# A 7x7 convolution split along x in another way: Toom-Cook at seven points over the whole image in place of two-way Karatsuba on halves

## The diff under test

The convolution along x is now four outputs from four taps, evaluated at seven points (0, 1/2, 2, -2, 1, -1, infinity), and the 7 taps are two such groups (the last point has one). A head is one step over the whole image: 13 x 4 x 3 = 156 matmuls of 392 columns, 468 in all. The input is transformed once, ahead of the q and k matmuls, on VectorE; the weights are combined on GpSimd and VectorE; ScalarE and VectorE take the seven products of a head out of PSUM and combine them. A head gives four softmax units in place of two from each half. Three more strips of windows are copied after the convolution.

```diff
-HALVES = 2
-STEPS = HALVES * NH
+NP = 7
+TILES = 15
+PN = ROWP * TILES
+XN = HP * TILES
+MN = ROWS2 * (W // 4)
+ZERO, HALF, TWO, MTWO, ONE, MONE, INF = range(NP)
+GROUPS = (2, 2, 2, 2, 2, 2, 1)
+GSCALE = (-1.0 / 2, 32.0 / 45, 1.0 / 36, -1.0 / 60, -1.0 / 3, 1.0 / 9, 1.0)
+KDVE = (MTWO, MONE, INF)
+KACT = (ZERO, HALF, TWO, ONE)
...
-UNITS = STEPS * 2
+UNITS = NH * 4
...
+    out = [("xt", ZERO), ("w", 0), ("qk", 0, 0), ("qk", 0, 1), ("w", 1)]
     prep = 0
+    for h in range(NH):
+        for k in range(NP):
+            out.append(("conv", h, k, 0))
+            if h or k:
+                out.append(("evac", h - (k == 0), (k - 1) % NP))
+            if h == 0:
+                if k + 2 < NP:
+                    out.append(("xt", k + 2))
...
+            ahead = NP * h + k + 2
+            if ahead < NP * NH:
+                out.append(("qk", *divmod(ahead, NP)))
+            if h and k < 4:
+                out.append(("soft_max", 4 * h - 4 + k))
+            if GROUPS[k] == 2:
+                out.append(("conv", h, k, 1))
+            if h == 0 and k + 2 < NP:
+                out.append(("w", k + 2))
+            if h and k < 4:
+                out.append(("soft_exp", 4 * h - 4 + k))
+            if h and 1 <= k < 5:
+                out.append(("probs", 4 * h - 5 + k))
...
+    out += [("evac", NH - 1, INF)]
+    out += [("strip", t) for t in range(1, 5)]
+    g = UNITS - 4
+    out += [("soft_max", g), ("soft_max", g + 1), ("windows", 1), ("soft_exp", g), ("probs", g), ("windows", 2), ("windows", 3),
+            ("soft_exp", g + 1), ("probs", g + 1)]
...
             def value_sum(zg):
-                e.wait_ge(al_ok, 2 * UNITS if 4 * q1 > HB else UNITS)
+                e.wait_ge(al_ok, 2 * UNITS if 4 * q1 > HB else 2 * UNITS - 4)
...
+            def weights(k):                                  # GpSimd; 10, 2, 5 and 2 operations of 392 columns
+                if k == TWO:
+                    scaled(2, dm_v(2), 4.0)
+                    added(2, slot(2), dm_v(0))
...
             def qk(h, k):                                    # TensorE
+                if h == 0:
+                    e.wait_ge(xt_ok, XT_READY[k])
                 for f in range(2):
+                    rhs = xt[:, k, :].rearrange("p (r n) -> p r n", n=TILES)[:, f:HP:2, :]
+                    last = e.matmul(qk_bank(gg)[64 * f:64 * f + 64, :], wqk[:, h, :], rhs, start=True, stop=True)
...
             def conv(h, k, part):
                 for y in range(YT):
                     for term, (wt, src) in enumerate(((wch, qkh), (wch, qkl), (wcl, qkh))):
+                        rhs = bass.AP(src, k * PN + y * TILES + part, [[NP * PN, 128], [TILES, 2], [2 * TILES, NB1], [1, NB1]])
+                        last = e.matmul(conv_bank(gg), wt[:, weight(k, part), y * 2 * NO:(y + 1) * 2 * NO], rhs,
...
+            def transform(k):                                # VectorE
+                if k == ZERO:
+                    cols = [[1, 4], [WP, HP], [4, TILES]]
+                    transformed(e.tensor_tensor(gx.rearrange("p s (r n) -> p s r n", n=TILES),
+                                                bass.AP(xp, 2, [[HP * WP, CA]] + cols),
+                                                bass.AP(xp, 0, [[HP * WP, CA]] + cols), ALU.subtract))
+                    mixed(xt[:, HALF, :], gx[:, 1, :], -4.0, gx[:, 3, :])
+                    mixed(xt[:, ZERO, :], gx[:, 0, :], -4.0, gx[:, 2, :])
+                    mixed(xt[:, ZERO, :], xt[:, ZERO, :], -0.5, xt[:, HALF, :])
...
+            def evac(h, k):                                  # VectorE; ScalarE copies the products of KACT
+                if k == MTWO:
+                    e.tensor_tensor(c, e2, m, ALU.add).then_inc(ev_ok, 1)
+                    e.tensor_tensor(d, e2, m, ALU.subtract).then_inc(ev_free, 1)
...
+                elif k == MONE:
+                    e.scalar_tensor_tensor(a, m, bh, e1, ALU.add, ALU.add).then_inc(ev_ok, 1)
+                    e.scalar_tensor_tensor(e1, e1, bh, m, ALU.add, ALU.subtract).then_inc(ev_free, 1)
+                    e.tensor_tensor(lg[:, 0, :], v0, a, ALU.add).then_inc(lg_ok, 1)
...
+                else:
+                    e.tensor_tensor(lg[:, 3, :], d, m, ALU.add).then_inc(ev_free, 1)
```

More of the change, by code:

```diff
@@ L122, in order @@
-    out += [("strip", 3), ("lg_odd", STEPS - 1), ("windows", 2), ("soft_max", UNITS - 2), ("windows", 3)]
+    for h in range(NH):
[6 more added lines that the diff above has]
+                    out.append(("xt", k + 2))
+                if k == 2:
+                    out.append(("bias",))
+            ahead = NP * h + k + 2
[11 more added lines that the diff above has]
+                out.append(("probs", 4 * h - 5 + k))
+            if h == 1:
+                if k == 0:
+                    out.append(("quantise",))
+                else:
+                    out += [("prep", n) for n in range(prep, min(prep + 2, 11))]
+                    prep = min(prep + 2, 11)
+            if h == NH - 1 and k == 1:
+                out.append(("strip", 0))
+            if h == NH - 1 and k == 5:
+                out.append(("windows", 0))
@@ L282, in build, with product, qk_bank, conv_bank @@
         XN_ROWS = ((0, 32), (32, H))
[L285 to L316, removed]
+        def product(h, k):
+            return NP * h + k
+        def qk_bank(gg):
+            return qk_ps[gg % 2][:, 0:PN]
+        def conv_bank(gg):
+            return conv_ps[gg % 2][0:2 * NO, 0:MN]
+        def weight(k, grp):
+            return 2 * k + grp
+        def dm_v(x):
+            return s_dm[:, :, :, x].rearrange("p o y -> p y o")
+        def weight_src(k, grp):
+            if k in (ZERO, INF):
+                return dm_v(3 if k == INF else 4 * grp)
+            slot = {HALF: (0, 1), TWO: (4, 8), MTWO: (5, 9), ONE: (10, 7), MONE: (11, 6)}[k][grp]
+            return s_t[:, slot, :].rearrange("p (y o) -> p y o", o=NO)
+        def weight_dst(t, k, grp):
+            return t[:, weight(k, grp), :].rearrange("p (y o) -> p y o", o=NO)
         def diagonal(slot, vy):
@@ L324, in unit, with lt_bank, lg_v @@
         def unit(g):
-            return g // 2 // NH, g // 2 % NH, g % 2
+            return g // 2 % 2, g // 4, g % 2
+        def lt_bank(g):
+            return PS[6] if g % 2 and g < UNITS - 2 else PS[3]
+        def lg_v(g, x):
+            half, h, a = unit(g)
+            return lg[:, x, (2 * a + half) * HB:(2 * a + half + 1) * HB]
         def probs_v(t, g, vy):
@@ L339, in strip_wait @@
         def strip_wait(e, t):
[L341 to L356, removed]
+            e.wait_ge(strip_ok, t + 1)
         def run(stages):
@@ L434, in _, with combined, slot, scaled @@
             e.tensor_tensor(gdv[:, 3:4], gdv[:, 3:4], mhalf[0:C, 0:1], ALU.pow).then_inc(gn_rs, 1)
-            def weights_low(k):
-                if k == 1:
+            comb = [0]
+            def combined(ins):
+                ins.then_inc(comb_ok, 1)
+                comb[0] += 1
+                e.wait_ge(comb_ok, comb[0])
+            def weights(k):
+                def slot(n):
+                    return s_t[:, n, :].rearrange("p (y o) -> p y o", o=NO)
+                def scaled(n, src, by):
+                    combined(e.tensor_scalar(slot(n), src, by, None, ALU.mult))
+                def added(n, a, b, op=ALU.add):
+                    combined(e.tensor_tensor(slot(n), a, b, op))
+                if k == TWO:
                     e.wait_ge(w_dm_in, 32)
                     e.wait_ge(dm_pad_ok, 1)
-                    e.tensor_copy(s_sum[:, :, :, 3:4], s_dm[:, :, :, 6:7])
-                    e.tensor_tensor(s_sum[:, :, :, 0:3], s_dm[:, :, :, 0:6:2], s_dm[:, :, :, 1:6:2], ALU.add)\
-                     .then_inc(wsum_ok, 1)
-                if k == 2:
+                    scaled(2, dm_v(2), 4.0)
+                    added(2, slot(2), dm_v(0))
+                    scaled(3, dm_v(3), 4.0)
+                    added(3, slot(3), dm_v(1))
+                    scaled(3, slot(3), 2.0)
+                    added(4, slot(2), slot(3))
+                    scaled(6, dm_v(6), 4.0)
+                    added(6, slot(6), dm_v(4))
+                    scaled(7, dm_v(5), 2.0)
+                    added(8, slot(6), slot(7))
+                elif k == MTWO:
+                    added(5, slot(2), slot(3), ALU.subtract)
+                    added(9, slot(6), slot(7), ALU.subtract)
+                elif k == ONE:
+                    added(2, dm_v(0), dm_v(2))
+                    added(3, dm_v(1), dm_v(3))
+                    added(10, slot(2), slot(3))
+                    added(6, dm_v(4), dm_v(6))
+                    added(7, slot(6), dm_v(5))
+                elif k == MONE:
+                    added(11, slot(2), slot(3), ALU.subtract)
+                    added(6, slot(6), dm_v(5), ALU.subtract)
+                if k in COMB_READY:
+                    assert comb[0] == COMB_READY[k]
+                if k == MONE:
                     const(e.tensor_copy(identb[:, :], ident[:, :]))
```

(151 more changed lines are left out.)

369 lines of the change are left out of this document (162 added, 207 removed).

## The program it belongs to

```python
qk = jnp.concatenate([(q * scale).reshape(B * nh, hd, H, W), k.reshape(B * nh, hd, H, W)], axis=1)
attn = jax.lax.conv_general_dilated(qk, w_dm, window_strides=(1, 1), padding=[(PAD, PAD), (PAD, PAD)], ...)
attn = attn + b_dm + bias_table.T
attn = jax.nn.softmax(attn, axis=2)                       # over 49 offsets
vw = jnp.stack([v_pad[..., i // WIN:i // WIN + H, i % WIN:i % WIN + W] for i in range(WIN * WIN)], axis=3)
out = x + w_proj @ jnp.sum(vw * attn[:, :, None], axis=3) + b_proj
t = t + attention(layernorm(t))
t = t + ffn(layernorm(t))
```

## Baseline

| | before |
|---|---|
| time, median of 3 (lowest to highest) | 345.29 us (344.67 to 345.83) |
| the profiled execution's own time | 345.29 us |
| span of the profiled core | 343.6 us |
| PE busy, matmuls | 286.3 us (83%), 2090 |
| PE weight loads busy | 217.4 us (63%) |
| VectorE (DVE) busy | 183.8 us (54%) |
| ScalarE (ACT) busy | 118.2 us (34%) |
| GpSimd (POOL) busy | 71.0 us (21%) |
| share of L544, the convolution's matmuls, in the chain that ended last | 41% |
| granted TensorE clock from 0 to 200 us, and from 200 to 240 us | 1.00, 0.87 |

### One profiled run, no edit

One profiled execution on the slowest core, in us unless ns is written; L12 is line 12 of the kernel. 1 busy time (PEld: TensorE's weight loads), 2 busy tenths in 40 slices (PEclk: granted clock), 3 DMA queues, 4 the chain that ended last, 5 costly groups with the idle time before them and its releaser, 6 DMA issues.

```text
span 343.6 us, 5340 instructions; the slowest of 8 cores (341.4 to 343.6 us)
## 1 busy us (share of the span) xinstructions
PE 286.3 (83%) x2090; PEld 217.4 (63%) x2090; DVE 183.8 (54%) x480; ACT 118.2 (34%) x221; POOL 71.0 (21%) x89
## 2 busy tenths in 40 slices
PE   0225998999999999999999999598999984768662
PEld 0104776877777887787788887596888853334430
DVE  4616895245314525442452235787777752378862
ACT  0154540022112212310221022465676631058883
POOL 6004992000000000000000001300522232123542
PEclk9999999999999999999999999859999996567655
DMA  7940000000000000000000000000000000000012
GB/s 167 146 44 0 2 0 2 2 0 0 2 0 0 2 0 1 2 0 2 0 1 2 0 0 2 0 2 2 2 3 5 2 0 2 0 1 20 27 36 60
DMA packets 9577, 4.62 MB, mean 13 GB/s; under 512 B 8495, under 2 KB 9360, under 8 KB 9552
## 3 DMA queue, kind: packets, MB, share of 16 engines
q1 hardware_dynamic: 3248, 3.04, 3.8%
q10 hardware_dynamic: 6304, 1.23, 2.7%
HBM read 3.07 MB, written 1.20 MB: 12 GB/s over the span
## 4 chain that ended last, share of the span: by engine, by line
PE 64%; DVE 9%; issue 4%; POOL 4%; ACT 2%; POOLq 0%; DVEq 0%; ACTq 0%
PE bank L544 41%; PE bank L607 5%; PE bank L636 5%; PE bank L625 4%; PE bank L592 2%; PE bank L521 2%; POOL trs L471 2%; DVE q L1006 2%; DVE tst L996 2%; PE bank L581 1%; PE bank L662 1%; PE bank L681 1%; DVE tmv L1000 1%; POOL xo L483 1%; PE bank L676 1%
## 5 line engine op out<-in xcount | busy, mean ns | idle before, releaser
L544 PE MATMUL bank<-qkh,wch 128*98 128x392 f32 (+1 forms) x264 | 98.3, 372 | 10.1 <-issue 10.1
L544 PE MATMUL bank<-qkl,wch 128*98 128x392 f32 (+1 forms) x264 | 96.0, 363 | 0.0
L544 PE MATMUL bank<-qkh,wcl 128*98 128x392 f32 (+1 forms) x264 | 95.9, 363 | 0.0
L544 PEld LDWEIGHTS bank<-qkh,wch 128*98 128x98 f32 x264 | 44.2, 167 | 25.6 <-issue 17.7
L544 PEld LDWEIGHTS bank<-qkh,wcl 128*98 128x98 f32 x264 | 44.0, 167 | 8.4
L544 PEld LDWEIGHTS bank<-qkl,wch 128*98 128x98 f32 x264 | 44.2, 167 | 7.2
L464 POOL TENSOR_TENSOR qkl<-qks,qkh 128x252 fp32r<-128x252 f32 (+1 forms) x12 | 7.4, 618 | 132.8 <-ACT qkh L720 132.7
L980 DVE TENSOR_TENSOR vl<-bank,vh 100x388 f16<-100x388 f32 x49 | 25.0, 557 | 11.6 <-ACT vh L720 11.6
L764 ACT ACTIVATE ex<-ex 98x392 f32<-98x392 f32 x12 | 6.4, 531 | 61.1 <-DVE ex L952 61.1
L975 DVE TENSOR_TENSOR al<-bank,ah 100x392 f16<-100x392 f32 x24 | 12.6, 562 | 26.6 <-ACT ah L720 26.4
L913 DVE TENSOR_TENSOR qkl<-bank,qkh 128x504 fp32r<-128x504 f32 (+1 forms) x12 | 12.1, 1023 | 26.0 <-ACT qkh L720 26.0
(11 more groups left out here) (152 smaller groups left out, 467.8 us busy)
## 6 DMA issues: line engine op xcount, KB each, us to landing
ah<-in_L_conv_w_dm ACTq DMA_DIRECT2D x2, 600.2 KB, 12.2
x<-in_x SPq DMA_DIRECT2D x2, 588.0 KB, 6.8
out<-xo SPq DMA_DIRECT2D x7, 168.0 KB, 2.1
zx<-in_L_ffn_W SPq DMA_DIRECT2D x2, 144.0 KB
zx<-in_L_conv_w_qkv SPq DMA_DIRECT2D x1, 108.0 KB
wa<-in_L_attn_Wqkv SPq DMA_DIRECT2D x1, 108.0 KB
zx<-in_L_conv_w_proj SPq DMA_DIRECT2D x1, 36.0 KB
wv<-in_L_conv_w_qkv SPq DMA_DIRECT2D x1, 36.0 KB
```

The source lines that it names most:

```text
L544: last = e.matmul(conv_ps[prod][0:2 * NO, 0:RP * w], wt[:, x0 + part, y, :], rhs, start=(part == 0 and y == 0 and term == 0), stop=(part = ...
```

## Timing with the edit

Change in run time: +2.6%.

The changed kernel takes 354.28 us (median of 4, 353.14 to 354.94) against 345.31 us before: a ratio of 1.0257, with a 95% interval of 1.0223 to 1.0291. It is 2.6% slower, with 324 of 792 convolution matmuls gone. The profiled execution took 353.86 us, its span is 352.1 us.

What follows compares the result with a forecast made beforehand. The prediction took TensorE to bound the kernel from about 30 us to the last convolution matmul at 213.7 us. Its terms, -65 + 9 + 6 - 2 + 12 = -40 us, less 3 us, gave 345.3 - 37 = 308 us, between 298 and 321.

Steps and rivals of the forecast that it cites:

- TensorE's saving: Convolution on TensorE: 324 fewer matmuls at 0.20 us remove 65 us; 9 more q and k pairs cost 9 us.
- Head 0: First head: some 37 us of work on VectorE against 39 us on TensorE, with 6 us lost to stalls.
- The price of a transform operation: VectorE's operations, the transform's among them, counted at 567 ns for 392 columns.
- The start: Before the convolution: first transform, some 7 us, fits VectorE's 7.95 us wait for weights; smaller weight pieces start convolution 2 us earlier.
- Later heads hidden: Heads after the first: about 30 us on VectorE against 45 us on TensorE, so VectorE's work is hidden.
- The end: After the last convolution matmul: the last head's softmax in series exposes 10 us more, plus 2 us for a lower clock.
- The strongest way to end slower: Convolution heads paced by VectorE and GpSimd, products 8.8 us against about 6, exposed softmax added: about 350 us; chance slower 0.05.
- small waits: Anywhere in the kernel: an allowance of 3 us for waits not counted, given as 3 us less gain.

## Looking back

### Why the prediction was wrong

The main cause of the slowdown is VectorE's transform of the input, which stands ahead of TensorE in the first head; the softmax of the last head, which nothing hides any more, comes second. With the 17 transform operations left out (and the same number of columns fed to TensorE) the first head took 43.8 us in place of 70.9, and the kernel 323.0 us, 31 us less than the changed kernel's 354.3 us and 22 us under the kernel before. Leaving out the two softmax units that the first value sums wait for gave 339.5 us, 15 us less. With both left out, and GpSimd's weight work too, it took 305.0 us. Each of the two costs alone is larger than the 9 us that the change lost.

The prediction was 308 us, with a range up to 321. Step by step:

- **TensorE's saving, 65 us for 324 matmuls at 0.20 us, less 9 us for more q and k matmuls: right.** In head 2 TensorE is busy for 43.20 of 43.21 us, against the 45 us forecast. Matmuls of the new access pattern start 4.93 / 24 = 0.205 us apart, and with the other costs removed head 0 took 40.2 us, against 39 forecast without stalls. Where nothing else is in the way, the algorithm does what it promises.
- **Head 0, "37 us on VectorE against 39 us on TensorE", so 6 us of stalls: the step that failed.** The head took 70.9 us, 26 more than the 45 forecast. The size of VectorE's work was off by less: it was busy for 44.8 us in the head. The error is in comparing two totals as if they could run side by side. Both engines work through their queues in order, and only the first two products are ready ahead. TensorE has 12 matmuls, 3.7 us, before it meets the q and k matmuls of the third product; VectorE needs 17.6 us to get there, 7.9 of them for the transform and most of the rest for the weights of the second product. Twelve more matmuls that were ready stood behind that pair in TensorE's queue, and no run put them ahead. TensorE waits 15.2, 7.7 and 2.1 us, and then runs for a while at half the clock: the granted clock is 0.78 over the head, where it was 1.00 in the whole convolution before. What had to be compared was the work ahead of each product, not the work of the head.
- **The price of a transform operation.** I took 567 ns for 392 columns from an operation that reads PSUM; in proportion, 930 columns are 1.35 us. They took less, 1.13 us, while GpSimd was idle, but 1.72 to 2.07 us beside GpSimd's weights, and 1.82 us where they read every fourth column. The 17 operations took 32 us in all, where the rate gives 27. Without GpSimd's weights the kernel took 347.1 us, 7.2 us less; once the transform was gone, leaving them out gave 0.8 us, which is within the spread of the runs. So GpSimd's work matters through VectorE's, and hardly by itself.
- **The start, 2 us earlier: wrong, 1.9 us later.** The transform was thought to fit in 7 us of idle time; it ran from 15.6 to 28.0 us, 12.4 us: its first operation, which reads every fourth column, took 6.8 us with and without GpSimd's weights, and the next three 1.7 to 2.0 us each with them and 1.1 us without. With the transform left out the first convolution matmul came at 26.1 us in place of 31.4.
- **Later heads hidden: right for head 2, wrong for head 1,** with 57.2 us where 45 were forecast. I did not see in the diff that the small weight products lost their second PSUM bank. TensorE waits 7.4 us in all for VectorE to empty the one that is left, and pays again in the clock, 0.91 over the head. Head 1 took 54.7 to 57.6 us in all runs whose q and k matmuls read adjacent columns, with and without the transform, so this third cost is its own; its cause is read from the trace, and no run isolated it.
- **The end, 10 us exposed and 2 us for the clock: right in mechanism, too small.** The gap between the last convolution matmul and the first value sum grew by 18.1 us, and the rest by 1.3 us. With the two softmax units left out the gap was 7.0 us. I had put every operation at 0.57 us; the combination of the products alone goes on for 5.6 us after the last matmul, 3.3 of them because GpSimd copies strips at that moment.
- **The strongest way to end slower** was named as VectorE and GpSimd pacing TensorE through dependent operations in all heads, at about 350 us. The mechanism was right in part: dependent work on VectorE did pace TensorE, but mainly in the first head, with 7 us of it from GpSimd, and the convolution took 171 us and not the 184 of before. That 350 came so near to 354 is therefore partly luck: the later start and the longer end made up for it. Its chance of 0.05 was far too small for a kernel in which the new work of the first head was within 2 us of TensorE's by the prediction's own count.

The misses add up. The start was 4 us worse than forecast (1.9 lost in place of 2 gained), head 0 by 26 us, head 1 by 12 and the end by 7 to 8; head 2 was 2 us better, and 3 us had been allowed for small waits. That is 44 to 45 of the 46 us between 308 and 354.

The Trainium skill's page "SBUF — State Buffer", section "Who interferes with whom", says that a VectorE instruction with two inputs in SBUF contends with a GpSimd instruction that reads SBUF, and one with at most one such input (outside the two-port modes) does not. This case agrees: the transform, both inputs in SBUF, went from 1.13 to 1.72 to 2.07 us beside GpSimd, while the split of q and k, with one input in PSUM, took 0.64 us both at 30.6 us, beside it, and at 59.8 us, when it was idle. The first operation of the transform is another case: it took 6.8 us with and without GpSimd's weights, and GpSimd's operation beside it was the one that ran long (4.48 us).

### What to carry to other kernels

When a change takes matmuls off TensorE and pays with elementwise work, compare the two engines product by product in queue order: how many us of TensorE's work are ready when it reaches the first instruction that needs the new result, and how many us the other engine still has ahead of that result. Look too at whether ready work stands behind the waiting instruction in the same queue, as 12 matmuls did here. Totals per stage hide this, above all in the first pass, where nothing of a previous pass fills the wait. Ask the same at the end of the stage: what was hidden behind the last pass, and what hides it now that the passes are fewer and longer.

### What the runs showed of the hardware

- TensorE's fp32 matmuls of 465 columns take 1.00 us a pair from the compact transformed tile, 1.07 us from 15 adjacent columns of each second row, and 1.83 us from every fourth column, at a granted clock of 1.00: a step of 16 bytes between columns made them 1.7 times as slow. The Trainium skill's page "SBUF — State Buffer", section "Door 1: The DMA port swizzle", tells of lines of 16 bytes in SBUF and of a penalty for each access that goes to a new one; the runs agree. It also puts 4 fp32 as how far one can stride for free; a step of 4 fp32 was not free here. Steps of 2 and 3 were not run. VectorE's transform operations of 930 columns show it too: 1.82 us from every fourth column of the image, 1.13 us from a compact tile, both with GpSimd idle.
- Contention runs both ways and is large: GpSimd's scaling of 392 columns took 1.19 us when VectorE's only operation had an input in PSUM and up to 4.48 us beside VectorE's transform. With the combined weights left out, a GpSimd select of 96x96 that takes 0.29 us by itself (at 57.0 us of the changed kernel) took 6.76 us beside VectorE's first transform operation, and ended 0.2 us after it. On the other side, VectorE's operation of 0.56 us took 2.21 us beside a copy of about 2.0 us.
- TensorE's clock fell to 0.50, the 1.2 GHz level, in the 15 us stretch without work, and to half after each of three waits of only 1.9 us (matmuls 0.33 us apart at 130 us). After waits of 1.4 us in the same head, and of 1.57 us in the kernel before, it stayed at 1.00. In the convolution before, with TensorE busy 182.6 of 184.2 us, it was 1.00 throughout.
